# All 25 taps of a local convolution on TensorE, as 32x32 diagonal blocks in sixteen tiles

**Profiler page.** The page is one execution under the profiler, slowest core; times in us unless marked ns, Lnnn a source line. Parts: engine busy times, 40 slices in busy tenths (PEclk is TensorE's granted clock), DMA queues, the critical chain, the costliest instruction groups (busy, mean ns, idle before and its releaser), DMA issues. The chain is left out here.

```text
span 2869.4 us, 59110 instructions
## 1 busy us (share of the span) xinstructions
PE 2581.9 (90%) x23458; PEld 1472.7 (51%) x23458; DVE 2221.0 (77%) x2747; ACT 1675.3 (58%) x2599; POOL 290.4 (10%) x332
## 2 busy tenths in 40 slices
PE   6999999599999999999999777938988989878878
PEld 2444444255556665555666444424444554666565
DVE  7999999589888988888888623169999715775785
ACT  3011111499999999999999214035555331786662
POOL 0000000000000000000000001057777310000000
PEclk9999999699999999999999888958999999768857
DMA  5142321601010101011010203589999510000002
GB/s 181 58 144 97 118 86 44 179 5 44 7 41 7 43 5 44 9 39 44 4 44 7 76 11 92 149 312 409 408 395 403 231 78 1 6 2 2 1 2 118
DMA packets 98897, 283.03 MB, mean 99 GB/s; under 512 B 12204, under 2 KB 44460, under 8 KB 94484
## 3 DMA queue, kind: packets, MB, share of 16 engines
q0 software_dynamic: 42112, 152.08, 13.5%
q1 hardware_dynamic: 43036, 106.25, 12.3%
q10 hardware_dynamic: 13504, 21.11, 2.1%
HBM read 232.05 MB, written 47.34 MB: 97 GB/s over the span
## 5 line engine op out<-in xcount | busy, mean ns | idle before, releaser
L988 ACT ACTIVATE att_exp<-att_scores,att_affine_now 128x1368 f32<-128x1368 f32 x771 | 1035.0, 1402 | 11.8 <-PE att_scores L919 11.1
L919 PE MATMUL att_scores<-att_q_stack,att_k_stack 128*32 128x456 f16 x9276 | 822.1, 358 | 25.7 <-DMA att_k_stack<-unit_parts 17.0
L953 PE MATMUL att_pv<-att_exp,att_v_stack 128*32 128x456 f32 x4608 | 824.4, 547 | 1.1 <-issue 1.1
L1050 DVE TENSOR_TENSOR att_exp_sum<-att_exp_sum,att_exp 128x1368 f32<-128x1368 f32 x384 | 607.9, 1583 | 19.9 <-ACT att_exp L988 2.3
L919 PEld LDWEIGHTS att_scores<-att_q_stack,att_k_stack 128*32 128x32 f16 x9276 | 361.7, 96 | 364.5 <-ACT att_exp L988 212.5
L933 PE MATMUL att_pv<-att_exp_sum,att_pick 128*32 128x456 f32 x1158 | 538.8, 547 | 0.0
L402 PE MATMUL conv_pm<-conv_points,conv_w_points 128*128 128x504 f32 (+2 forms) x928 | 396.4, 587 | 0.7 <-ACT conv_stage L492 0.7
L1046 DVE TENSOR_TENSOR att_exp_sum<-att_exp 128x1368 f32<-128x1368 f32 x192 | 304.0, 1583 | 112.1 <-ACT att_exp L988 112.1
L1686 POOL DMA_INDIRECT dcn_gathered<-corner_table,corners_index x288 | 271.3, 942 | 233.1 <-SPq L1679 126.7
L953 PEld LDWEIGHTS att_pv<-att_exp,att_v_stack 128*32 128x32 f32 x4608 | 250.7, 110 | 85.2 <-issue 2.6
L402 PEld LDWEIGHTS conv_pm<-conv_points,conv_w_points 128*128 128x128 f32 x928 | 174.7, 190 | 222.4 <-issue 220.8
(11 more groups left out here) (255 smaller groups left out, 2840.6 us busy)
## 6 DMA issues: line engine op xcount, KB each, us to landing
corner_table<-off_x_turned SPq DMA_DIRECT2D x64, 256.0 KB, 3.9
conv_w_even<-in_w_v SPq DMA_DIRECT2D x12, 960.0 KB, 4.8
att_q_stack<-unit_parts SPq DMA_DIRECT2D x36, 256.0 KB, 6.0
att_k_stack<-unit_parts SPq DMA_DIRECT2D x36, 256.0 KB, 6.8
unit_parts<-conv_stage ACTq DMA_DIRECT2D x8, 1024.0 KB, 4.0
conv_w_odd<-in_w_v SPq DMA_DIRECT2D x12, 640.0 KB, 6.0
conv_w_even<-in_w_k SPq DMA_DIRECT2D x12, 384.0 KB, 3.0
att_v_stack<-v_turned SPq DMA_DIRECT2D x9, 512.0 KB, 10.4
```

The source lines that it names most:

```text
L919: mm = pe.matmul(sc[k:k + HD, mt % 2, c, 0:QC], ks[:, s, mt * P + k:mt * P + k + HD], qs[:, s, BEGIN[nb] + c * QC:BEGIN[nb] + (c + 1) * QC ...
L953: mm = pe.matmul(pv[c * HD:(c + 1) * HD, slot, 0:QC], vs[s][:, mt, :], e[:, mt % R, c, :], start=mt == 0, stop=mt == MT - 1)
L988: act.activation(e[:, mt % R, :, :], sc[:, mt % 2, :, 0:QC], ACT.Exp, scale=rate, bias=cur[:, slot, 1:2]).then_inc(exped, 1)
L1050: dve.tensor_tensor(t, t, e[:, at + k, :, :], ALU.add).then_inc(added, 1)
```

**Old kernel.**

| | us |
|---|---|
| time, median of 3 | 2870.98 (2870.15 to 2873.2) |
| profiled execution: its time | 2871.19 |
| its span | 2869.4 |
| PE busy | 2581.9 (90%) |
| DVE busy | 2221.0 (77%) |
| ACT busy | 1675.3 (58%) |
| POOL busy | 290.4 (10%) |
| mean granted clock of TensorE | 0.923 of full |

**Reference program.**

```python
# the formula of layer 3, h = _gn(x), HEADS = 8, HD = 32
q, k, v = h @ Wq + bq, (h @ Wk + bk) * HD ** -0.5, h @ Wv + bv
lepe = depthwise_conv_5x5(v, Wlepe, padding="SAME") + blepe     # 25 taps for each channel
v1 = softmax(q_row @ k_row.T + mask_w) @ v                      # inside each line of the image
o  = softmax(q_col @ k_col.T + mask_h) @ v1                     # inside each column
x  = x + (o + lepe) @ Wo + bo
```

**Change tried.** Seven taps on TensorE and eighteen on VectorE become 25 on TensorE, all in the linear stage. A tap's weights are kept as 32x32 diagonal blocks; a matmul takes 32 channels of one chunk and one tap. Sixteen such tiles (four groups of 32 channels in the rows, four chunks in the columns) cover all 128 channels of four chunks; 4 sets of 25 x 16 matmuls make the convolution. As the columns stand for chunks, a set's sums lie in PSUM turned against `L`: partition group for the chunk, bank for the channel group. ScalarE and VectorE each move two of a set's four banks to `stage` with the bias, and 16 DMAs a set place them in `L`. The sets come after the products 19, 27, 35 and 42 of the 48. The diagonals are made by VectorE with two instructions and no longer by GpSimd. The turned copy of q has a tile of its own, `QT`, since `L` is now filled in this stage. In the axial stage nothing of the convolution is left.

```diff
-TAPS_ON_TENSOR = (CENTRE, 2, 7, 17, 22, CENTRE - 1, CENTRE + 1)
-LOCAL_BESIDE_LINEAR = 5
+TAP_ORDER = (CENTRE,) + tuple(t for t in range(LT) if t != CENTRE)
+CHUNKS_AT_ONCE = P // HD
+SETS = CB * NCH // CHUNKS_AT_ONCE
+SET_AFTER = (19, 27, 35, 42)
 def tap_area(c, t):
@@ -1835,65 +1837,83 @@
     def __init__(self, n, V_, L):
         self.V_, self.L = V_, L
         self.w = n.sb("w_local", [P, CB, LT])
-        self.bias = n.sb("b_local", [P, CB])
-        self.diag = n.sb("w_diagonal", [P, CB, len(TAPS_ON_TENSOR), P])
-        self.ps = n.ps("ps_local", [P, CH])
+        self.bias = n.sb("b_local", [P, CB, HPB])
+        self.eye = n.sb("eye_folded", [P, HD])
+        self.diag = n.sb("w_diagonal", [P, CB, LT, HD])
+        self.stage = n.sb("local_aside", [P, HPB, CH])
+        self.ps = n.ps("ps_local", [P, HPB, CH])
         self.diag_ready = n.sem("local_diagonal")
         self.summed = n.sem("local_summed")
-        self.begun = n.sem("local_begun")
-        self.done = n.sem("local_tap")
-        self.count = 0
-        rest = [t for t in range(LT) if t not in TAPS_ON_TENSOR]
-        self.left = [[(c, t) for i in range(0, NCH, 2) for t in rest for c in (i, i + 1)] for b in range(CB)]
-    def diagonals(self, pool, ident):
+        self.taken_act = n.sem("local_taken_by_act")
+        self.taken_dve = n.sem("local_taken_by_dve")
+        self.placed = n.sem("local_placed")
+    def diagonals(self, dve):
         for b in range(CB):
-            for i, t in enumerate(TAPS_ON_TENSOR):
-                pool.tensor_scalar(self.diag[:, b, i, :], ident[:, :], self.w[:, b, t:t + 1], None,
-                                   ALU.mult).then_inc(self.diag_ready, 1)
-    def chunk_on_tensor(self, pe, b, c):
-        k = b * NCH + c
+            dve.tensor_tensor(self.diag[:, b, :, :], self.eye[:, :].unsqueeze(1).to_broadcast([P, LT, HD]),
+                              self.w[:, b, :].unsqueeze(2).to_broadcast([P, LT, HD]), ALU.mult).then_inc(self.diag_ready, 1)
+    def taps(self, pe, k):
+        b, h = divmod(k, SETS // CB)
         if k == 0:
-            pe.wait_ge(self.diag_ready, CB * len(TAPS_ON_TENSOR))
+            pe.wait_ge(self.diag_ready, CB)
         else:
-            pe.wait_ge(self.begun, k)
-        for i, t in enumerate(TAPS_ON_TENSOR):
-            dy, dx, y0, y1, x0, x1 = tap_area(c, t)
-            mm = pe.matmul(padded(self.ps[:, :], SIDE)[:, y0 - c * ROWS:y1 - c * ROWS, x0:x1], self.diag[:, b, i, :],
-                           padded(self.V_[:, b, :], SIDE)[:, y0 + dy:y1 + dy, x0 + dx:x1 + dx],
-                           start=i == 0, stop=i == len(TAPS_ON_TENSOR) - 1)
+            pe.wait_ge(self.taken_act, HPB // 2 * k)
+            pe.wait_ge(self.taken_dve, HPB // 2 * k)
+        for t in TAP_ORDER:
+            for r in range(HPB):
+                rows = slice(r * HD, (r + 1) * HD)
+                for j in range(CHUNKS_AT_ONCE):
+                    c = h * CHUNKS_AT_ONCE + j
+                    dy, dx, y0, y1, x0, x1 = tap_area(c, t)
+                    mm = pe.matmul(padded(self.ps[j * HD:(j + 1) * HD, r, :], SIDE)[:, y0 - c * ROWS:y1 - c * ROWS, x0:x1],
+                                   self.diag[rows, b, t, :],
+                                   padded(self.V_[rows, b, :], SIDE)[:, y0 + dy:y1 + dy, x0 + dx:x1 + dx],
+                                   start=t == TAP_ORDER[0], stop=t == TAP_ORDER[-1], tile_position=(r * HD, j * HD))
         mm.then_inc(self.summed, 1)
-    def begin(self, act, b, c):
-        act.wait_ge(self.summed, b * NCH + c + 1)
-        act.activation(self.L[:, b, c * CH:(c + 1) * CH], self.ps[:, :], ACT.Identity,
-                       bias=self.bias[:, b:b + 1]).then_inc(self.begun, 1)
-    def steps(self, dve, b, k):
-        for c, t in self.left[b][:k]:
-            dy, dx, y0, y1, x0, x1 = tap_area(c, t)
-            out = padded(self.L[:, b, :], SIDE)[:, y0:y1, x0:x1]
-            src = padded(self.V_[:, b, :], SIDE)[:, y0 + dy:y1 + dy, x0 + dx:x1 + dx]
-            dve.wait_ge(self.begun, b * NCH + c + 1)
-            if self.count > 1:
-                dve.wait_ge(self.done, self.count - 1)
-            dve.scalar_tensor_tensor(out=out, in0=src, scalar=self.w[:, b, t:t + 1], in1=out,
-                                     op0=ALU.mult, op1=ALU.add).then_inc(self.done, 1)
-            self.count += 1
-        del self.left[b][:k]
+    def take_act(self, act, k):
+        act.wait_ge(self.summed, k + 1)
+        if k:
+            act.wait_ge(self.placed, 16 * HPB * CHUNKS_AT_ONCE * k)
+        for r in range(HPB // 2):
+            act.activation(self.stage[:, r, :], self.ps[:, r, :], ACT.Identity,
+                           bias=self.bias[:, k // (SETS // CB), r:r + 1]).then_inc(self.taken_act, 1)
+    def take_dve(self, dve, k):
+        dve.wait_ge(self.summed, k + 1)
+        if k:
+            dve.wait_ge(self.placed, 16 * HPB * CHUNKS_AT_ONCE * k)
+        for r in range(HPB // 2, HPB):
+            dve.tensor_scalar(self.stage[:, r, :], self.ps[:, r, :], self.bias[:, k // (SETS // CB), r:r + 1], None,
+                              ALU.add).then_inc(self.taken_dve, 1)
+    def place(self, sp, k):
+        b, h = divmod(k, SETS // CB)
+        sp.wait_ge(self.taken_act, HPB // 2 * (k + 1))
+        sp.wait_ge(self.taken_dve, HPB // 2 * (k + 1))
+        for r in range(HPB):
+            for j in range(CHUNKS_AT_ONCE):
+                c = h * CHUNKS_AT_ONCE + j
+                sp.dma_start(self.L[r * HD:(r + 1) * HD, b, c * CH:(c + 1) * CH],
+                             self.stage[j * HD:(j + 1) * HD, r, :]).then_inc(self.placed, 16)
...
-        ps_gn = n.ps("ps_gn", [P, CB * 2])
         ps = n.ps("ps", [P, 4, CH])
+        ps_gn = ps[:, 3, 0:CB * 2]
+        local = LocalConv(n, V_, X)
         loaded = n.sem("loaded")
         aside = n.sem("x_aside")
         ahead_loaded = n.sem("ahead_loaded")
@@ -1927,18 +1948,17 @@
             @block.sync
             def _(sp):
                 for t, d in ((w[:, :, :, :], w_dram), (bias[:, :, :], b_dram),
-                             (local.w[:, :, :], wl_dram), (local.bias[:, :], bl_dram)):
+                             (local.w[:, :, :], wl_dram), (local.bias[:, :, :], bl_dram), (local.eye[:, :], eye_dram)):
                     sp.dma_start(t, d).then_inc(loaded, 16)
                 for b in range(CB):
                     sp.dma_start(x3_dram[:, b, :], X[:, b, :]).then_inc(aside, 16)
                 load_ahead(sp, ahead, ahead_loaded)
                 sp.wait_ge(aside, 16 * CB)
+                sp.wait_ge(normed, CB * NCH)
+                for k in range(SETS):
+                    local.place(sp, k)
+                sp.wait_ge(local.placed, 16 * HPB * CHUNKS_AT_ONCE * SETS)
                 sp.wait_ge(ahead_loaded, 16 * len(ahead))
-            @block.gpsimd
-            def _(pool):
-                pool.wait_ge(loaded, 16 * 4)
-                local.diagonals(pool, ident)
             @block.scalar
             def _(act):
@@ -1948,28 +1968,28 @@
                     for b in range(CB):
                         act.activation(xn[:, b, c * CH:(c + 1) * CH], X[:, b, c * CH:(c + 1) * CH], ACT.Identity,
                                        scale=gn.scale[:, b:b + 1], bias=gn.shift[:, b:b + 1]).then_inc(normed, 1)
-                act.wait_ge(loaded, 16 * 4)
-                for i in by_act:
-                    c, m, ob = work[i]
+                act.wait_ge(loaded, 16 * 5)
+                for i, (c, m, ob) in enumerate(work):
+                    if i not in by_act:
+                        if i in SET_AFTER:
+                            local.take_act(act, SET_AFTER.index(i))
+                        continue
                     act.wait_ge(done, i + 1)
                     ins = act.activation((Q, K, V_)[m][:, ob, c * CH:(c + 1) * CH], ps[:, i % 4, :], ACT.Identity,
                                          bias=bias[:, m, ob:ob + 1])
                     if m == 0 and ob == 0:
-                        if c == 0:
-                            act.wait_ge(aside, 16 * CB)
-                            act.wait_ge(normed, CB * NCH)
-                        ins = act.activation(turned_lines(X[:, 1, :])[:, :, c * ROWS:(c + 1) * ROWS],
+                        ins = act.activation(turned_lines(QT[:, :])[:, :, c * ROWS:(c + 1) * ROWS],
                                              padded(ps[:, i % 4, :], SIDE).rearrange("p y x -> p x y"), ACT.Identity,
                                              bias=bias[:, m, ob:ob + 1])
                     ins.then_inc(moved_act, 1)
-                    if m == 0 and ob == CB - 1:
-                        local.begin(act, 0, c)
+                    if i in SET_AFTER:
+                        local.take_act(act, SET_AFTER.index(i))
             @block.tensor
             def _(pe):
-                gn.tensor_join(pe, ps_gn[:, :], gm[:, :])
-                pe.wait_ge(loaded, 16 * 4)
+                gn.tensor_join(pe, ps_gn, gm[:, :])
```

(61 more changed lines are left out.)

**Effect.** Change in run time: -0.63%.

| | before | after |
|---|---|---|
| time, median of 5 runs each, us | 2871.62 | 2855.54 |
| lowest and highest, us | 2870.15 to 2873.2 | 2846.42 to 2857.86 |
| ratio, 95% interval | | 0.9937 (0.9919 to 0.9954) |

The account below looks back on a forecast made before the run. TensorE was taken to bound the linear stage and VectorE the axial stage where the change acts. 2871 + 65 (linear) - 85 (axial) = 2851, say 2853 us, with 2805 to 2930 us to hold it 8 times in 10.

Parts of the forecast that it names:

- 65 us more: Linear stage: growth from 110 us of new taps, the 50 us of old ones gone, some 5 us for weights and handing over.
- 85 us less: Axial stage up to the output's products: 300 us against about 385 before, 85 us saved.
- 110 us of new taps: Linear stage: all 25 taps on TensorE as 3200 small instructions at 34 ns each.
- 50 of old ones: TensorE's seven old taps: 56 matmuls of 128x512, two instructions of 0.45 us each, 50 us.
- plus 5: Linear stage: some 5 us for weights and handing over.
- hide behind TensorE: Linear stage: the bias passes and the placing were to cost no time of their own beside TensorE.
- Row groups run together as column groups do: Linear stage: row groups seem to run together; sixteen tiles together at 0.45 us would make the taps 90 us.
- 34 ns an instruction, read from a burst with 64 columns: TensorE at full clock: 32 small instructions, alternating row groups, took 1.11 us; 64 columns would need 56 ns each.
- ScalarE's 265 us and 35 to 40 us of waits: Axial stage: ScalarE's 265 us and TensorE's 263 us stay; with waits at the ends of the four passes, 300 us.
- A clock at half through the axial stage: Axial stage: TensorE's clock at half throughout would eat most of the saving; 32 instructions took 1.92 us at half.
- VectorE's taps in the axial stage, 258 of 288 instructions and nearly 180 us: Axial stage before: 258 of 288 tap instructions run on VectorE, nearly 180 us of its 285 or more.
- strongest counter-case: Linear stage: only the four column groups overlap, taps take 360 us, about 3100 us; eight tiles together, 180 us, 2923 us.

**Why the prediction was right.**

The prediction named 2853 us, and 2855.54 us were measured. The main cause is a trade between two stages with different limits: the linear stage, bound by TensorE, paid for its new taps in full and grew by 58.5 us; the axial stage lost VectorE's taps and TensorE's, and shrank by 78.1 us. The total is closer than its parts: the prediction had 65 us more and 85 us less, each some 7 us too much, and the two errors cancel. That much is luck.

1. *The linear stage is bound by TensorE, so its taps are paid in full: right.* The prediction gave the stage 65 us more: 110 us of new taps, less 50 of old ones, plus 5. The trace shows four sets (800 instructions each, all 25 taps for four chunks) of 25.5 us, 102 us, against 47 us for the seven taps that went; TensorE stays busy for 187.45 of 187.50 us. The hand-over cost 3.5 us, at the end of the stage: TensorE stood idle for 4.60 us before the first score, where it had been 1.03 us, and the placing DMAs were issued until 2 us after the last move. So the placing of the last set did not hide behind TensorE, as the prediction had it; that of the other three did. Whether it is the whole of the 3.5 us was not tried.

2. *Row groups run together as column groups do: right, and it decides the outcome.* The prediction took sixteen tiles to work together. With the matmuls reordered so that only eight tiles could be at work, a set took 41.8 us and the kernel 2914.4 us, slower than before. With four tiles it took 152.3 us a set and 3372.5 us. Of the three orders tried, only the one that goes through all sixteen tiles before it returns to the first makes the kernel faster. That tiles work side by side stands in the Trainium skill, in "TensorEngine Tiling (Array Packing)", section "Key Properties": different tiles can load weights and multiply in parallel. The trace agrees: 31.8, 52.2 and 190 ns an instruction for sixteen, eight and four tiles, the last at half clock. With eight tiles a tap of four chunks still cost half of what it costs as 128x128 diagonals (1.67 against 3.33 us), but the 25 taps took 167 us, more than the 47 us of old taps and the 78 us of the axial stage that went.

3. *34 ns an instruction, read from a burst with 64 columns: close by number, and by luck.* It measured 31.8 ns. But in that burst only two tiles take turns, of 64 rows each and in the same column group, with 64 columns; it says nothing about sixteen tiles with some 490 columns. With eight tiles the streams alone give the pace, 0.42 us / 8 = 52 ns. For sixteen the same rule gives 26 ns, 83 us in all, and 102 were measured. With half the columns the sets still took 21.6 to 22.6 us, where the change's pace, halved with the columns, would give about 13.5. There another limit rules: 21 ns an instruction within a stretch of 128 and about 1 us between stretches, 29.3 ns in all. Why the change has 31.8 instead of 26 ns is not settled. The same limit may be the reason, or that two instructions in a row go to one tile, since each float32 matmul is two; no run tried either.

4. *The axial stage loses 85 us, because VectorE and TensorE both lose their part: right, 78.1 measured.* The prediction took ScalarE's 265 us and 35 to 40 us of waits, 300 us; the stage took 304.7, with ScalarE busy for 259.24. With VectorE's 18 taps alone left out the kernel before took 41 us less; with the seven TensorE taps of the second channel block alone left out, 29 us less; with both, 74 us less (2796.8 us), and its axial stage was then 309.1 us long, as against 304.7 in the changed kernel and 382.8 before. So VectorE's load is the larger part but not the whole: in eight of the stage's 64 items TensorE had 6 us of taps for each item, and there, in the kernel before from 2640 to 2680 us, it was TensorE that was busy throughout, and VectorE for 25.37 of the 40 us.

5. *A clock at half through the axial stage could eat most of it: that did not happen.* The granted clock of the axial stage was 0.76 after and 0.73 before. The stage lost the stretch of dense taps, in which it had been 1.0, and the mean still did not fall. The two loads pull it opposite ways: without VectorE's taps alone it was 0.80, without TensorE's alone 0.66, without both 0.76.

6. *VectorE's taps in the axial stage, 258 of 288 instructions and nearly 180 us: too much.* 228 ran there, 158 us by their own durations, and VectorE's busy time in the stage fell by 130 us (289.17 to 159.43): the recorded times of neighbouring instructions overlap a little, and busy time counts the overlap once. The forecast's sum did not use the 180 us. Nor did the 130 us come back whole, for VectorE was the limit in part of the stage only. Once its taps are gone ScalarE is busy for 259.24 of 304.70 us and TensorE for 248.59. The stage's longest waits are then VectorE's: 74.0 us in total for TensorE's scores and 56.5 us for ScalarE's exponentials.

The prediction's strongest counter-case, that the row groups do not overlap and fewer tiles work together, did not come true, but it had the price of fewer tiles right. For eight tiles it gave 2923 us, and the order with eight measured 2914.4. For four it gave about 3100 us, and 3372.5 were measured: it took the clock as given, and the clock halved.

**What to carry to other kernels.**

Work taken from a stage's busiest engine brings only what lies above the stage's next limit, not the busy time that it frees: leave out each load in turn, then both, and see where the stage stops. Small matmuls cost the less the more tiles are in flight, so the inner loops should go through all row and column groups, with the loop over what is summed (here the taps) outside them. Read the granted clock beside every rate of TensorE, since a wrong order can cost twice: the order with four tiles paid three times as much for an instruction, and then twice that when the clock halved.

**What the runs showed of the hardware that was not expected.**

- The clock fell with TensorE busy. With four tiles of 32x32 at work, one row group at a time, the granted clock went from 1.0 to 0.5 some 6 us into the first set and stayed there to its end, and it fell within some 6 us in the other three too; with eight and with sixteen tiles it stayed at 1.0 in all sets. Before the fall TensorE had run large products at full clock and then 32x32 tiles in four column groups, without idle time. So in the records TensorE was busy throughout, and the clock fell all the same.
- With half the columns the small matmuls came in stretches of 128 instructions, 2.72 us each, with 0.3 to 1.3 us of idle time before each, put down to no other engine. What fills the pauses no run shows.
- Sixteen tiles against the whole array: 32 instructions at 31.8 ns, 1.02 us, do a tap for four chunks of 128 channels, which as 128x128 diagonals took four times 0.83 us (5.83 us for seven). So packing sixteen diagonal blocks made a tap 3.3 times cheaper, of 4 at best. Of the sixteen tiles' own speedup the Trainium skill ("TensorE: Matmul & The Clock Gate", "Measured speedup vs the span model") gives 10.6 for a packing of 4 by 4. No run here had one tile at a time, so that this figure is neither borne out nor refuted.
